# A state-space layer's elementwise product handed from GpSimd to VectorE, with four smaller moves around it

## The diff under test

- du (`dt_times_x`) leaves GpSimd for VectorE: in unit u behind the twelfth scan for unit u+2, and twice elsewhere: for unit 1 behind unit 0's seventh scan, for unit 2 behind unit 1's sixth. ScalarE, which writes dt, now also waits for the du before.
- Of the 16 later gathers, six ahead of unit 0, six and four inside it become eight and eight inside it.
- TensorE spreads B's rows for unit 1's first VectorE product ahead of dt's sum for unit 2.
- Of the last group's four C products, three went on VectorE and one on GpSimd; now GpSimd has the first three and VectorE the last.
- At the end four products with zeros (`add_nought`, twice two) are left out.

```diff
@@ -464,12 +464,6 @@
             pool.wait_ge(sem("idx_ready"), 1)
             for t in range(TB):
                 gather(t)
-            def dt_times_x(u):
-                pool.wait_ge(sem("dt_ready"), u + 1)
-                wait(pool, "du_in_dram", 16 * u)
-                pool.wait_ge(sem("x_ready"), u + 1)
-                pool.tensor_tensor(du[:], dt[:], x_of(u), ALU.mult).then_inc(sem("du_ready"), 1)
-
             def input_product(u, r):
                 pool.wait_ge(sem(f"duS_in_{u % 2}"), spread(u))
                 pool.wait_ge(sem(f"repB_in_{u % 2}"), spread(u))
@@ -486,8 +480,6 @@
                 row = repC[:, u % 2, r, :].unsqueeze(1).broadcast_to([P, NQ, T])
                 pool.tensor_tensor(st[:, r], st[:, r], row, ALU.mult).then_inc(sem("hc_ready"), 1)
 
-            for t in range(TB, TB + 6):
-                gather(t)
             ch.step(pool.memset(fold[:], 0.0))
             for m in range(4):
                 fill_where(fold[:], [[-1, 32]], -32 * m, 1.0)
@@ -501,25 +493,23 @@
                     by_c(u - 1, NR - 1)
                 if u == 0:
                     pool.wait_ge(sem("dt_first_1"), 64)
-                    for t in range(TB + 6, TB + 12):
+                    for t in range(TB + 0, TB + 8):
                         gather(t)
-                    dt_times_x(1)
                 if 2 in on_pool(u):
                     input_product(u, 2)
                 by_c(u, 0)
                 if u == 0:
-                    for t in range(TB + 12, TILES):
+                    for t in range(TB + 8, TILES):
                         gather(t)
                 by_c(u, 1)
                 if u + 1 < UNITS:
                     input_product(u + 1, 0)
                 by_c(u, 2)
-                if u + 2 < UNITS:
-                    dt_times_x(u + 2)
             u = UNITS - 1
-            pool.wait_ge(sem("scanned"), scan_nth(u, NR - 1, NQ - 1))
-            pool.tensor_tensor(st[:, NR - 1, NQ - 1], st[:, NR - 1, NQ - 1], repC[:, u % 2, NR - 1, :], ALU.mult) \
-                .then_inc(sem("hc_ready"), 1)
+            for q in range(NQ - 1):
+                pool.wait_ge(sem("scanned"), scan_nth(u, NR - 1, q))
+                pool.tensor_tensor(st[:, NR - 1, q], st[:, NR - 1, q], repC[:, u % 2, NR - 1, :], ALU.mult) \
+                    .then_inc(sem("hc_ready"), 1)
 
         @block.tensor
         def _(pe):
@@ -849,6 +839,7 @@
             pre(2)
             sum_states(0, 1)
             bc(2)
+            b_rows(1, 1)
             sum_dt(2)
             for u in range(1, UNITS):
                 second, third = u - 1 in ENDS, u - 2 in ENDS
@@ -856,7 +847,7 @@
                     pre(u + 2)
                 if u - 2 in QUICK:
                     turn_normed(u - 2)
-                if is_unit(u):
+                if 1 < u < UNITS:
                     b_rows(u, 1)
                 if is_unit(u - 1):
                     add_nought(1)
@@ -936,9 +927,9 @@
             turn_normed(before)
             for q in range(NQ):
                 if q < NQ - 1:
-                    pe.wait_ge(sem("hc_dve"), q + 1)
+                    pe.wait_ge(sem("hc_ready"), NR * UNITS + q)
                 else:
-                    pe.wait_ge(sem("hc_ready"), NR * UNITS)
+                    pe.wait_ge(sem("hc_dve"), 1)
                 mm = pe.matmul(ps[32 * q:32 * q + 32, Y, :], fold[:], st[:, NR - 1, q],
                                start=False, stop=True, skip_group_check=True)
             mm.then_inc(sem("folded"), 1)
@@ -949,10 +940,8 @@
             hidden(before, 0)
             hidden(before, 1)
             hidden(before, 2)
-            add_nought(2, start=True)
+            hidden(before, 3)
             turn_normed(last)
-            hidden(before, 3)
-            add_nought(2, start=True)
             logits(last)
             experts_out(before)
             turn_choice(last)
@@ -1054,6 +1043,7 @@
             def dt_out(u):
                 sc.wait_ge(sem("dt_ps"), u)
                 wait(sc, "dt_in_dram", 16 * u)
+                sc.wait_ge(sem("du_ready"), u)
                 sc.activation(dt[:], ps[:, PRE, :], ACT.Copy).then_inc(sem("dt_ready"), 1)
 
             def bc_out(u):
@@ -1403,6 +1393,12 @@
                 dve.scalar_tensor_tensor(e_[:], ps[:, PRE, :], -1.0, e_[:], ALU.add, ALU.subtract) \
                    .then_inc(sem("sp_c"), 1)
 
+            def dt_times_x(u):
+                dve.wait_ge(sem("dt_ready"), u + 1)
+                wait(dve, "du_in_dram", 16 * u)
+                dve.wait_ge(sem("x_ready"), u + 1)
+                dve.tensor_tensor(du[:], dt[:], x_of(u), ALU.mult).then_inc(sem("du_ready"), 1)
+
             def way_b_out():
                 dve.wait_ge(sem("wT_ps"), 5)
                 ch.mark(dve.tensor_copy(flat(wT[:, 6:10, :]), ps[:, 3, :]))
@@ -1580,6 +1576,8 @@
                     if u - 2 in QUICK:
                         choice(u - 2)
                 if p == 5:
+                    if u == 1:
+                        dt_times_x(2)
                     if is_unit(u - 1):
                         by_gate(u - 1)
                 if p == 7:
@@ -1604,6 +1602,8 @@
                         start_residual(CB + u - 2)
                     if is_unit(u):
                         input_product(u, 3)
+                    if u + 2 < UNITS:
+                        dt_times_x(u + 2)
                     if u - 1 in QUICK:
                         norm_newton(NCH + nth(u - 1))
                 if p == 13:
@@ -1649,6 +1649,8 @@
                     ch.wait()
                 if p == 5:
                     input_product(0, 2)
+                if p == 6:
+                    dt_times_x(1)
                 if p == 8:
                     input_product(0, 3)
                 if p == 15:
@@ -1664,11 +1666,10 @@
                     scan(u, p // NQ, p % NQ)
                     between(u, p)
             last, before = UNITS - 1, UNITS - 2
-            for q in range(NQ - 1):
-                dve.wait_ge(sem("scanned"), scan_nth(last, NR - 1, q))
-                dve.wait_ge(sem(f"repC_in_{last % 2}"), 64 * (last // 2 + 1))
-                dve.tensor_tensor(st[:, NR - 1, q], st[:, NR - 1, q], repC[:, last % 2, NR - 1, :], ALU.mult) \
-                   .then_inc(sem("hc_dve"), 1)
+            dve.wait_ge(sem("scanned"), scan_nth(last, NR - 1, NQ - 1))
+            dve.wait_ge(sem(f"repC_in_{last % 2}"), 64 * (last // 2 + 1))
+            dve.tensor_tensor(st[:, NR - 1, NQ - 1], st[:, NR - 1, NQ - 1], repC[:, last % 2, NR - 1, :], ALU.mult) \
+               .then_inc(sem("hc_dve"), 1)
             y_by_z(last)
             best_expert(before)
             first_best()
```

## The computation

```python
def selective_scan(u, dt, Bm, Cm, A, Dp):
    def step(h, inp):
        u_t, dt_t, B_t, C_t = inp
        dA = jnp.exp(dt_t[..., None] * A)
        h = h * dA + (dt_t * u_t)[..., None] * B_t[:, None, :]
        y = jnp.einsum('bdn,bn->bd', h, C_t)
        return (h, y)
    ...
    return jnp.swapaxes(ys, 0, 1) + u * Dp

def mamba(u, in_w, conv_w, conv_b, xproj_w, dt_w, dt_b, A_log, Dp, out_w):
    x, z = jnp.split(u @ in_w.T, 2, axis=-1)
    x = silu(dwconv_causal(x, conv_w, conv_b))
    x_dbl = x @ xproj_w.T
    dt = jax.nn.softplus(x_dbl[..., :R] @ dt_w.T + dt_b)
    Bm, Cm = x_dbl[..., R:R + N], x_dbl[..., R + N:]
    y = selective_scan(x, dt, Bm, Cm, -jnp.exp(A_log), Dp)
    return y * silu(z) @ out_w.T

h = layer_slice[input_ids]                      # 64 columns of the table
h = h + attn(layernorm(h), ...)                 # two mambas, gated, and out_w
h = h + ffn(layernorm(h), ...)                  # argmax router, one expert a token
```

## Where the time went without the edit

| what | value |
|---|---|
| device time, three runs | 579.67, 596.22, 596.28 us; median 596.22 us |
| the profiled execution, its own time and its span | 583.61 us, 581.8 us |
| busy share of the span: PE, DVE, ACT, POOL | 81%, 84%, 64%, 81% |
| the chain that ended last, by engine | DVE 38%, PE 32%, ACT 11%, issue 10%, POOL 4% |
| mean granted clock of TensorE | 0.914 of full speed |

### One profiled run, no edit

How to read it: one execution, slowest core, us unless ns; L and a number is a source line. 1 busy time by engine, 2 the same in 40 slices (tenths; PEclk the granted TensorE clock), 3 DMA queues, 4 the chain that set the end, 5 groups by cost and what they waited for, 6 DMA issues and landing times.

```text
span 581.8 us, 5699 instructions
## 1 busy us (share of the span) xinstructions
PE 473.0 (81%) x1661; PEld 180.8 (31%) x1661; DVE 489.8 (84%) x607; ACT 372.1 (64%) x651; POOL 472.8 (81%) x156
## 2 busy tenths in 40 slices
PE   2548795987979797988898899888988896786797
PEld 1212242232323232323333433242334332232243
DVE  3406598598989999999999899999998889999931
ACT  1127868567676868676777587769683864564433
POOL 5730359799897989899999999999999889989500
PEclk9858899898988989798999799999996997697999
DMA  5731949675828292939394849392939392910000
GB/s 60 27 9 65 210 106 203 164 177 123 189 77 178 76 207 72 198 79 201 92 198 114 185 118 204 99 215 94 207 113 192 113 180 82 205 23 0 9 1 18
DMA packets 51008, 71.05 MB, mean 122 GB/s; under 512 B 16498, under 2 KB 17442, under 8 KB 50978
## 3 DMA queue, kind: packets, MB, share of 16 engines
q1 hardware_dynamic: 47986, 69.36, 52.9%
q0 software_dynamic: 1024, 1.05, 3.7%
q10 hardware_dynamic: 1968, 0.29, 0.3%
HBM read 60.19 MB, written 10.49 MB: 121 GB/s over the span
## 4 chain that ended last, share of the span: by engine, by line
DVE 38%; PE 32%; ACT 11%; issue 10%; POOL 4%; another core or an unknown queue 3%; ACTq 1%; DVEq 0%
DVE st L1490 22%; DVE st L1475 8%; PE ps L615 4%; POOL st L487 3%; PE ps L714 3%; ACT ps L1070 2%; PE ps L702 2%; PE ps L789 2%; PE ps L690 2%; PE ps L677 2%; PE ps L654 2%; PE ps L590 2%; ACT L968 2%; PE ps L642 2%
## 5 line engine op out<-in xcount | busy, mean ns | idle before, releaser
L487 POOL TENSOR_TENSOR st<-st,repC 128x2048 f32<-128x2048 f32 x63 | 285.6, 4537 | 21.3 <-ACT carry L1076 15.0
L1490 DVE TENSOR_TENSOR_SCAN st<-ps,carry,st 128x512 f32<-128x512 f32 x192 | 235.7, 1267 | 4.0 <-ACT ps L1070 3.4
L1070 ACT ACTIVATE ps<-dtS,negA 128x512 f32<-128x512 f32 x256 | 171.2, 682 | 60.8 <-DVE st L1490 59.0
L478 POOL TENSOR_TENSOR st<-duS,repB 128x2048 f32<-128x2048 f32 x30 | 136.1, 4535 | 0.0
L1490 DVE TENSOR_TENSOR_SCAN st<-ps,zero,st 128x512 f32<-128x512 f32 x64 | 79.0, 1269 | 6.8 <-ACT ps L1070 6.4
L1475 DVE TENSOR_TENSOR st<-duS,ps 128x2048 f32<-128x2048 f32 x33 | 74.9, 2271 | 7.4 <-issue 7.0
L702 PE MATMUL ps<-st,fold 128*32 128x512 f32 x504 | 69.4, 624 | 13.4 <-POOL st L487 13.4
L459 POOL DMA_INDIRECT x<-in_L_tok_ple_table,idx x32 | 30.6, 955 | 41.0 <-DMA dtS<-dt_dram 28.7
L615 PE MATMUL ps<-act,wT 128*128 128x512 f32 x128 | 57.7, 593 | 0.3 <-ACT act L1014 0.3
L654 PE MATMUL ps<-xr,wT 128*32 128x512 f32 x32 | 20.6, 733 | 25.4 <-DVE st L1475 25.4
L690 PE MATMUL ps<-Bw,nought 128*128 128x512 f32 x74 | 41.1, 648 | 0.0
(11 more groups left out here) (140 smaller groups left out, 644.1 us busy)
## 6 DMA issues: line engine op xcount, KB each, us to landing
repC<-bc_dram SPq DMA_DIRECT2D x64, 256.0 KB, 10.6
duS<-du_dram SPq DMA_DIRECT2D x60, 256.0 KB, 4.7
dtS<-dt_dram SPq DMA_DIRECT2D x60, 256.0 KB, 7.7
repB<-bc_dram SPq DMA_DIRECT2D x60, 128.0 KB, 2.9
dt_dram<-dt SPq DMA_DIRECT2D x16, 256.0 KB, 2.9
du_dram<-du SPq DMA_DIRECT2D x16, 256.0 KB, 2.0
bc_dram<-bc_sb SPq DMA_DIRECT2D x16, 64.0 KB
dtS<-dt_dram SPq DMA_DIRECT2D x8, 128.0 KB, 3.1
```

The source lines that it names most:

```text
L478: pool.tensor_tensor(st[:, r], duS[:, u % 2], row, ALU.mult).then_inc(sem("dbu_pool"), 1)
L487: pool.tensor_tensor(st[:, r], st[:, r], row, ALU.mult).then_inc(sem("hc_ready"), 1)
L1070: sc.activation(decay_bank(u, r, q), dtS[:, u % 2, q], ACT.Exp, scale=negA[:, way(u), q, r:r + 1]).then_inc(sem("decay_ready"), 1)
L1490: dve.tensor_tensor_scan(st[:, r, q, order], decay_bank(u, r, q)[:, order], st[:, r, q, order], first, ALU.mult, ALU.add).then_inc(sem("sc ...
```

## Expected

GpSimd and VectorE were taken to limit the middle by turns. Terms -2 + 2 - 4.2, about -4 us, put 579.67 at 575.5 and 596.22 at 592; leaning to the lower, with scatter allowed: 579 us, range 571 to 593.

## On the chip

The kernel now needs 4.0% more time.

The changed kernel took 603.08 us (median of 10 runs, 596.87 to 605.65). Ten runs of the kernel before beside them had a median of 592.99 us (579.06 to 596.28). The ratio is 1.0395, with a 95% interval of 1.0336 to 1.0455: slower by 4%. (The ratio, like those of the experiments, is to the faster runs before, here three at 579 to 580 us, and leaves out the other seven, at 591 to 596 us, as disturbed; the two medians alone give 1.017.) The profiled execution took 598.37 us, with a span of 596.5 us.

What follows compares the result with a forecast made beforehand.

Steps and rivals of the forecast that it cites:

- First failed step: Middle: one du costs GpSimd 1.28 us and VectorE 0.69; VectorE takes on 15, 10.4 us.
- Second failed step: Middle: 2 us gained in some seven saturated units, about 0.3 each; 2 us lost in the first five.
- Third failed step: Tail: the zero products at 564.61 (1.98 us) stand ahead of the last logits; leaving them out gives 2 us.
- way to slower: VectorE's 10.4 us all on the chain, TensorE's clock falling in the tail: about 607 us; chance of slower 0.06.
- Fourth failed step: Unit 0: the gathers move inside GpSimd's waits, counted as 0.
- Moving B's rows ahead of dt's sum: Unit 1's start: VectorE's 7.04 us idle hardly shortens, as log1p's error still needs dt's sum; counted as 0.
- the 2.2 forecast: Tail: three VectorE products (2.86 us) ahead of the last sums become one, GpSimd's three under the last scans: 2.2 us.

## Afterwards

### Why the prediction was wrong

The prediction was 579 us, faster; the kernel took 603.08 us and is 4% slower.

**The main cause is du's place on VectorE.** With du alone put back on GpSimd and all the rest of the change kept, the kernel took 573.53 us, 1.5% less than before it; with du alone moved to VectorE it took 607.12 us, 4.4% more. In the traces the stretch from unit 0 to unit 14 (the middle) falls from 431.5 us to 408.7 when du goes back. ScalarE's new wait for the du before is not what costs: in the changed kernel's trace no engine is listed as waiting for du, and in each of the other traces with du on VectorE ScalarE did so once, for 1.9 to 4.3 us.

**First failed step: the size of du on VectorE, 0.69 us.** That came from the one du which VectorE already made, at 53.8 us, while GpSimd had nothing to do. Beside GpSimd's work it took 1.88 us on average over the 15. In the trace it waits for the GpSimd product that is running, then takes its 0.6 us, and GpSimd's next product is stretched by about 0.45 us (4.95 to 5.02 us instead of 4.53). The condition is that both its inputs, dt and x, lie in SBUF: at one and the same place in the program, from unit 3's on, VectorE's du took 1.25 to 4.05 us (median 3.9) with both inputs in SBUF and 0.66 us in every unit with dt read from PSUM, and the kernel took 625.15 and 589.83 us. (The second kernel also lets TensorE wait for du before it writes that PSUM bank again.) The Trainium skill, "SBUF — State Buffer", section "SBUF: two separate sides", describes this: VectorE and GpSimd share a pair of SBUF ports as "an exclusive lock, not a bandwidth split", which a VectorE instruction with two SBUF inputs and a GpSimd instruction that reads SBUF take for their whole length. The trace agrees: in the changed kernel 13 of 13 du from 119 us on ended 0.58 to 0.61 us behind a change of GpSimd's product. The trace of the kernel before held a hint: VectorE's three C products in the tail, also 128x512 with two SBUF inputs, took 2.86 us. The first, which met a GpSimd product, took 1.66 us and ended 0.54 us behind that product's end; the other two took 0.68 us each. The 2.86 us were read as a price, and their excess was not asked about.

**Second failed step: the middle comes out even, with 2 us lost although VectorE has spare time and 2 us given back by GpSimd's relief.** VectorE's idle 2 to 3 us in 32 to 36 was no room. What VectorE spent on du came out in the middle roughly one for one (0.81 to 1.15), whichever way it was spent:

| kernel (the rest of the change kept) | the 15 du from unit 1's on, sum on VectorE (us) | middle (us) | over du on GpSimd |
|---|---|---|---|
| du on GpSimd | 0 | 408.7 | 0 |
| behind the ninth scan, dt from PSUM | 13.3 | 424.0 | 15.3 |
| as changed, behind the twelfth scan | 28.2 | 431.5 | 22.8 |
| behind the ninth scan, both from SBUF | 50.1 | 458.5 | 49.8 |

The reading that fits is that VectorE is on the loop that sets a unit's time (of the chain of work that ended last it has 38% of the span before and 49% after, more than any other engine): its idle time is waits inside that loop, and they stay when it gets more work (with dt from PSUM it was still busy for only 33.91 of 36 us between 413 and 449). GpSimd was full in some windows (36.00 of 36 us before), but relieving it gave nothing back that shows. What it was spared became its own wait for VectorE's scans (by way of ScalarE's copy of the carry), here before the change, with the whole change, and with the change but du back:

```profile
POOL st L487 <- ACT carry L1076: 15.0, 13, 2.3
```

```profile
POOL st L481 <- ACT carry L1066: 37.7, 27, 2.8
```

```profile
POOL st L487 <- ACT carry L1074: 12.5, 11, 3.0
```

With dt read from PSUM this wait was 36.7 us too, so it is not only the long du that makes it.

**Third failed step: leaving out the zero products gives 2 us.** It had the wrong sign. They stood in the way of the last logits, but kept TensorE at its full rate. In the changed kernel the granted clock fell to the lower of its two levels (1.2 and 2.4 GHz) 10.5 us behind unit 15's y times z, just as the router's products began behind a wait of 0.98 us, and stayed there for 20.5 us. The granted clock of the last stretch is 0.70 instead of 0.98, each pair of the last expert products takes 1.91 us instead of 1.02, and the tail to the last add 32.8 us instead of 25.8. With the four zero products put back, and with them the old order of the fourth hidden product and the last transposes, it took 25.8 us again, and the whole kernel 596.95 us; the order alone was not tried.

All seven traces go the same way: with the zeros (three kernels) the last stretch has a granted clock of 0.98 to 0.99 and takes 28.2 to 28.6 us, without them (four) 0.70 to 0.78 and 31.7 to 35.2 us. But the zeros are not all that sets the fall. In the kernel with du back on GpSimd it came 5.2 us behind y times z, ahead of the place where the zeros had stood (7.7 us behind it in the kernel before), lasted 13.7 us and was over before the last expert products, which took 1.02 us a pair; what made it come so early is not shown. The prediction named a falling clock in its way to slower, but gave it no price, there or in the sum: its "about 607 us" is 596.22 and 10.4 us for du. That 603.08 us lies near it is luck, for by the traces the middle cost 19.1 us and the tail 7.0, and the start gave 10.4 back.

**Fourth failed step: the gathers were counted as 0, but the first norm came 8 us earlier.** Six gathers of 1.25 us each (start to start) no longer stand ahead of unit 0. ScalarE's first norm output started at 27.66 to 27.92 us in the five traces with 16 gathers ahead of unit 0, and at 35.83 and 35.97 in the two with 22, one of these with only du moved. In the kernel before and the changed one, each with GpSimd's last leading gather above it:

```profile
31.29 0.95 POOL L459 DMA_INDIRECT x<-in_L_tok_ple_table,idx  x1 [0.30 <-issue]
...
35.83 1.57 ACT L1008 ACTIVATE tall<-ps,ln_b,ln_g 64x512 f32<-64x512 f32 x2 [15.04 <-remote]
```

```profile
23.53 0.94 POOL L459 DMA_INDIRECT x<-in_L_tok_ple_table,idx  x1 [0.30 <-issue]
...
27.72 1.57 ACT L997 ACTIVATE tall<-ps,ln_b,ln_g 64x512 f32<-64x512 f32 x2
```

The stretch to unit 0 became 10.4 us shorter; about 1 us of it goes with B's rows (next paragraph), and the rest beyond the 8 us is not assigned. This hid a good part of the loss: the profiled span grew by 14.7 us, from -10.4 at the start, +19.1 in the middle, -1.0 in the last unit and +7.0 in the tail.

**What held.** Moving B's rows ahead of dt's sum was counted as 0. It closed VectorE's wait before its input product, but log1p's error (a VectorE step of the softplus) held the scans nearly as long: from the start of log1p's error for unit 2 to that of unit 1's second scan it took 11.8 us before (100.33 to 112.15) and 10.8 after (90.92 to 101.75). The three C products on GpSimd gave 1.0 us between units 14 and 15 in the changed kernel and 2.1 with du back, of the 2.2 forecast.

**What stays open.** What ScalarE waited for at the start is not named in the trace ("remote"); the seven traces fit that the gathers held it, and the other parts of the change act later in the program, but no run moved the gathers alone, and by what means they held it is not shown. How the 22.8 us divide between the wait and the product itself at the change's own place was not tried with an input in PSUM there; by the rows, 18.1 of the 26.8 us of the 13 late du are wait. The account of the span is that of the two traced executions, 583.61 and 598.37 us; why the changed kernel's other runs took up to 605.65 us is open.

### To carry to other kernels

Before work goes from GpSimd to VectorE, look where its inputs lie: with both in SBUF it costs the rest of GpSimd's running instruction, and a row measured while GpSimd was idle doesn't show that; keep one input in PSUM, as this kernel's VectorE input products do (here GpSimd was still the better place, with 573.53 us against 589.83). Idle time in a busy share is room only if the engine is off the loop that sets the period: ask what happens to that loop when the engine gets 1 us more. Padding work on TensorE is to be priced with the clock of what comes behind it, not by its own duration.

### What the runs showed of the hardware that was not expected

- A VectorE product of two SBUF inputs and a GpSimd product did not overlap: du's duration followed GpSimd's schedule, from 0.67 to 5.01 us for one shape. With dt in PSUM it was 0.657 to 0.667 us, 13 times.
- Gathers issued by GpSimd early on went along with a stall of ScalarE; its first norm output started 4.0 to 4.7 us behind the start of the last of them, whether that was the 16th or the 22nd, though that norm reads only what the first four gathers write.
- Leaving out eight matmul instructions of zeros took the granted clock of the last stretch from 0.98 to 0.70, and putting them back, with the old order of their neighbours, brought 0.99. With du on GpSimd and without the zeros it was 0.78, and the fall came ahead of the zeros' old place.
